# Two banks in turn for layer 3's count products, with layer 2's two pairwise sums moved into one bank

## What was changed

The two aggregates of a pair no longer go to banks 0 and 1 but side by side into bank 0. VectorE adds them at the head of the next step, ahead of the one-hots and weightings, after both groups of the pair are done, and TensorE begins a pair only after both adds of the pair before. Bank 1, so freed, takes every second unit of layer 3, and a unit waits for the add of the unit before last.

```diff
@@ layout
         FIRST_UNIT = 2
+        UNIT_BANK = (7, 1)
@@ VectorE, fused_step
             def fused_step(i, s, starts):
+                for a in pair_at(i, s, LAG + 1):
+                    dve.wait_ge(s_agg, i * TURN + (a // 2 * 2 + 2))
+                    if within(i, a, 1):
+                        dve.wait_ge(s_aad, i * TURN + a)
+                    w = ACC[:, bass.ds(starts[a + (12 if not isinstance(i, int) or i > 0 else 0)], P)]
+                    nc.vector.tensor_tensor(w, w, PS[:, 0, a % 2 * P:(a % 2 + 1) * P], ALU.add).then_inc(s_aad, 1)
                 for a in pair_at(i, s, LAG):
...
                     nc.vector.tensor_tensor(m, m, PS[:, 2 + par, :], ALU.max).then_inc(s_lk, 1)
-                for a in pair_at(i, s, LAG + 1):
-                    dve.wait_ge(s_agg, i * TURN + (a + 1))
-                    if within(i, a, 1):
-                        dve.wait_ge(s_aad, i * TURN + a)
-                    w = ACC[:, bass.ds(starts[a + (12 if not isinstance(i, int) or i > 0 else 0)], P)]
-                    nc.vector.tensor_tensor(w, w, PS[:, a % 2, 0:P], ALU.add).then_inc(s_aad, 1)
...
                     w = A3[:, u * WIDTH3:(u + 1) * WIDTH3]
-                    nc.vector.tensor_tensor(w, w, PS[:, 7, 0:WIDTH3], ALU.add).then_inc(s_da, 1)
+                    nc.vector.tensor_tensor(w, w, PS[:, UNIT_BANK[u % 2], 0:WIDTH3], ALU.add).then_inc(s_da, 1)
@@ TensorE, fused_step
                     pe.wait_ge(s_wgt, i * TURN + (a + 1))
-                    if within(i, a, 2):
-                        pe.wait_ge(s_aad, i * TURN + (a - 1))
+                    if a % 2 == 0 and within(i, a, 2):
+                        pe.wait_ge(s_aad, i * TURN + a)
                     for k in range(GT):
-                        last = nc.tensor.matmul(PS[:, a % 2, 0:P], ring(a % TURN)[:, k, :], OH[:, (a % 2) * GT + k, :], start=k == 0, stop=k == GT - 1)
+                        last = nc.tensor.matmul(PS[:, 0, a % 2 * P:(a % 2 + 1) * P], ring(a % TURN)[:, k, :], OH[:, (a % 2) * GT + k, :], start=k == 0, stop=k == GT - 1)
...
-                    pe.wait_ge(s_da, g * UNITS3 + (u + ADDED))
-                    to = PS[:, 7, 0:WIDTH3].rearrange("p (c d) -> p c d", d=CH)
+                    pe.wait_ge(s_da, g * UNITS3 + (u + ADDED - 1))
+                    to = PS[:, UNIT_BANK[u % 2], 0:WIDTH3].rearrange("p (c d) -> p c d", d=CH)
```

## The program it belongs to

```python
# layer 2
x_i = h_l[tgt]; x_j = h_r[src]
e = jnp.sum(jax.nn.leaky_relu(x_i + x_j, 0.2) * att, axis=-1)
seg_max = jax.ops.segment_max(e, tgt, num_segments=num_nodes)
exp_e = jnp.exp(e - seg_max[tgt])
seg_sum = jax.ops.segment_sum(exp_e, tgt, num_segments=num_nodes)
alpha = exp_e / jnp.clip(seg_sum[tgt], 1e-16)
out = jax.ops.segment_sum(x_j * alpha[..., None], tgt, num_segments=num_nodes) + bias
# layer 3
norm = dinv[src] * dinv[dst]
agg = jax.ops.segment_sum((x @ W)[src] * norm[:, None], dst, num_segments=n)
out = relu(relu(agg + b) @ W_ln.T + x)
```

## Baseline

| what | value |
|---|---|
| time, median of 3 (range) | 3314.4 us (3310.19 to 3321.29) |
| the profiled execution's own time / its span | 3322.74 us / 3320.9 us |
| TensorE matmul busy, whole span | 2841.8 us (86%) |
| VectorE busy | 1934.0 us (58%) |
| ScalarE busy | 1293.1 us (39%) |
| GpSimd busy | 2010.7 us (61%) |
| granted TensorE clock, mean | 0.932 |

### Profiler output for the unedited kernel

The page is one execution under the profiler, slowest core; times in us unless marked ns, Lnnn a source line. Parts: engine busy times, 40 slices in busy tenths (PEclk is TensorE's granted clock), DMA queues, the critical chain, the costliest instruction groups (busy, mean ns, idle before and its releaser), DMA issues.

```text
span 3320.9 us, 66534 instructions
## 1 busy us (share of the span) xinstructions
PE 2841.8 (86%) x18215; PEld 2251.7 (68%) x18216; DVE 1934.0 (58%) x3785; ACT 1293.1 (39%) x3028; POOL 2010.7 (61%) x1949
## 2 busy tenths in 40 slices
PE   5898998898999985999968878888888888888888
PEld 2777777777777774898847666666666665666554
DVE  6676777777777755333340466556555555555554
ACT  3444444444444435100053445334333433343313
POOL 3677777777777771777702777565556464646500
PEclk8999989999999987999987899999999999999999
DMA  5455555555545543777704446555555554555534
GB/s 141 129 164 170 162 170 162 162 169 161 172 162 172 163 146 90 199 212 206 202 1 128 131 120 166 144 151 140 147 141 149 143 148 134 155 140 147 143 100 136
DMA packets 510091, 496.06 MB, mean 149 GB/s; under 512 B 50029, under 2 KB 438087, under 8 KB 509831
## 3 DMA queue, kind: packets, MB, share of 16 engines
q1 hardware_dynamic: 431128, 286.66, 30.3%
q0 software_dynamic: 61568, 126.21, 14.6%
q10 hardware_dynamic: 17264, 81.73, 6.2%
HBM read 396.32 MB, written 98.09 MB: 149 GB/s over the span
## 4 chain that ended last, share of the span: by engine, by line
PE 32%; DVE 5%; issue 5%; ACT 3%; DMA 2%; POOL 2%; DVEq 1%; ACTq 0%; SPq 0%; POOLq 0%
PE PS L2725 11%; PE PS L2712 5%; PE PS L2664 5%; PE PS L2667 5%; ACT MSG L1297 2%; PE PS L2675 2%; DVE AD L2131 2%; POOL HT L1007 1%; PE PS L2747 1%; DMA HT<-table,IDX 1%; DVE AD L2097 1%; PE PS L2554 1%; DMA table<-G 0%; DVE MSG L2091 0%; PE PS L2764 0%
## 5 line engine op out<-in xcount | busy, mean ns | idle before, releaser
L942 POOL DMA_INDIRECT G<-table,IDX x832 | 908.9, 1092 | 287.8 <-issue 269.6
L1007 POOL DMA_INDIRECT HT<-table,IDX x624 | 613.5, 983 | 329.9 <-issue 195.0
L2419 PE MATMUL PS<-EL 128*128 128x196 bf16 x3200 | 611.5, 360 | 16.9 <-DVE EL L1841 16.5
L1163 ACT CAST HT<-PS 128x392 bf16<-128x392 f32 x800 | 388.1, 485 | 518.4 <-PE PS L2419 516.3
L2419 PEld LDWEIGHTS PS<-EL 128*128 x3200 | 452.4, 145 | 125.2 <-issue 35.8
L2725 PE MATMUL PS<-H,rels 128*128 128x448 bf16 x1232 | 358.1, 374 | 121.2 <-DVE AD L2131 119.4
L2387 PE MATMUL PS<-OH,MSG 128*128 128x128 f32 x1664 | 362.2, 302 | 105.7 <-ACT MSG L1157 73.2
L1297 ACT ACTIVATE MSG<-PS 128x512 f32<-128x512 f32 x208 | 124.2, 597 | 787.4 <-PE PS L2667 781.6
L1007 POOL DMA_INDIRECT G<-table,IDX x208 | 205.6, 988 | 336.2 <-issue 173.4
L2091 DVE TENSOR_TENSOR MSG<-MSG,PS 128x512 f32<-128x512 f32 x208 | 142.7, 687 | 429.0 <-ACT MSG L1297 423.4
L2387 PEld LDWEIGHTS PS<-OH,MSG 128*128 128x128 f32 x1664 | 287.9, 213 | 145.7 <-issue 73.9
(11 more groups left out here) (279 smaller groups left out, 4706.4 us busy)
## 6 DMA issues: line engine op xcount, KB each, us to landing
counts<-HT ACTq DMA_DIRECT2D x100, 784.0 KB
H<-counts SPq DMA_DIRECT2D x154, 448.0 KB, 4.2
HT<-counts SPq DMA_DIRECT2D x119, 448.0 KB, 3.6
EA<-dst_line SPq DMA_DIRECT2D x208, 256.0 KB
EA<-in_edge_attr_dram SPq DMA_DIRECT2D x207, 256.0 KB
G<-table,IDX POOLq DMA_INDIRECT x1300
EA<-hl_table SPq DMA_DIRECT2D x208, 64.0 KB
HT<-table,IDX POOLq DMA_INDIRECT x624
```

Of the source, the lines that this page charges most:

```text
L942: nc.gpsimd.indirect_dma_start(G[:, slot, :], None, (table[0], table[2])[n], bass.IndirectOffsetOnAxis(IDX[:, slot:slot + 1], 0)).then_inc ...
L1007: nc.gpsimd.indirect_dma_start(ring(s)[:, k, :], None, table[2], bass.IndirectOffsetOnAxis(IDX[:, at:at + 1], 0)).then_inc(s_gath[s % RING ...
L1163: nc.scalar.copy(STAGE[:, cc % 2, :, pair * 2 * DW:(pair + 1) * 2 * DW].rearrange("p b (w d) -> p b w d", w=2), PS[:, 4 + pair % 4, 0:2 * ...
L2419: last = nc.tensor.matmul(to, rows_here, KEY[:, pair % 4, :, 2 * w + k], start=k == 0, stop=k == 1)
```

## Expected

TensorE was taken to set the pace in layer 2's loop; of about 165 us of removable waits a fifth would return, leaving 130 us: 3314 - 130 = 3184 us, predicted as 3185 us, range 3150 to 3240 us.

## Timing with the edit

New time over old: 0.9378, so faster.

| | before | after |
|---|---|---|
| time, median (range) | 3313.24 us (3310.19 to 3321.29) | 3109.63 us (3100.43 to 3113.62) |
| profiled span | 3320.9 us | 3108.8 us |
| TensorE busy, whole span | 2841.8 us (86%) | 2792.3 us (90%) |
| granted TensorE clock, mean | 0.932 | 0.941 |

The ratio is 0.9378, with a 95% interval of 0.9359 to 0.9397: 204 us less, against a forecast of 130 us and outside the range of 3150 to 3240 us.

A forecast was written before the change was run, and what follows sets the result against it.

The forecast's parts named there:

- which waits go: Layer 2's loop: TensorE's waits for VectorE's adds, 101.5 us at layer 3's units and 47.4 us at the pair's aggregation, would go.
- nothing else takes over the pace: Layer 2's loop: VectorE, busy 594.6 us, and GpSimd, 572 us of 1040, would not become the pace at 890 us.
- the adds at the head of VectorE's step cost TensorE nothing: Pair steps: readiness comes 3.3 us after a pair's products, while TensorE has some 5 us of work, so aggregation should not wait.
- The strongest case for a slower kernel: VectorE's step: every pair's weights late, 1.8 us for 104 pair steps, 187 us, ending near 3370 us; chance of slower 0.04.
- the term of the waits: Layer 2's loop: removable TensorE idle time, 149 us in the 1040, about 165 us over the loop; 130 us expected net.
- a fifth coming back as other waits: Layer 2's loop: a fifth of the ceiling returns as TensorE waits for softmax shares and ScalarE's one-hots, leaving 130 us.
- the term of the clock: Layer 2's loop: the prediction quoted TensorE's granted clock, 0.95 to 0.96, but claimed no gain from it.

## Afterwards

### Why the prediction named the main cause and missed the size

**What the time came from.** The main cause is that TensorE, which paces layer 2's loop, no longer waits for VectorE to empty the bank it writes next. In the loop its idle time fell from 195.5 us to 39.2 us, 156 us of the 212 us between the two profiled executions. The other 56 us are busy time. Some 40 us of it is the clock: the same matmuls ran faster, because without these waits TensorE's granted clock in the loop was 0.99, where it had been 0.96, and (1 - 0.96) x 1248 = 50 us lost to the lower level became (1 - 0.99) x 1036 = 10 us (the distance of the mean clock from 1.00, times the stretch). The rest, some 16 us, fits the ends of matmuls: those ahead of a wait show their whole length, some 0.14 us that otherwise lies under the next one, and TensorE's waits in the loop went from 164 to 39, which makes some 17 us. Both shares are estimates from the traces.

**Right: which waits go, and that nothing else takes over the pace.** Before, layer 3's units waited 119.4 us for the add of the unit before, and the pair's aggregation 56.4 us for the pairwise add, over the whole loop. After, both are zero. GpSimd (660 us busy of 1036) and VectorE (713 us) had been put down as too idle to become the pace, and they did not: TensorE is busy 98% of the middle of the loop.

**Right: the adds at the head of VectorE's step cost TensorE nothing.** The strongest case for a slower kernel was that VectorE, held there by both products of the last pair, would deliver the weights late (about 3370 us). VectorE does wait there, 35.4 us over the loop, and TensorE never waits for the pair's one-hots or weighted rows in turn, since a unit, the sums and the logits lie between.

**Too small: the term of the waits.** It was put at 165 us with a fifth coming back as other waits, 130 us net. The two waits were 119.4 + 56.4 = 176 us over the loop, and of other waits only one grew by much, that for the softmax shares, to 17.9 us, a tenth. Net idle time saved: 156 us.

**Missing: the term of the clock.** This is the step that failed most. The prediction took TensorE's busy time of 887 us in 1040 us as fixed, because no work was removed. It quoted the granted clock of 0.95 to 0.96 for the same stretches and put no price on it. The trace of the kernel before had the price: behind 15 of 18 waits of 2.38 us, a unit of 12 products took 3.6 to 4.5 us instead of 2.27 us, in the slowest case with 0.37 us from product to product instead of 0.19 us, at a granted clock of 0.50. A clock of 0.96 between two levels of 1.0 and 0.5 means that 8% of the stretch ran at the lower one, and running all of it at the higher would save some 0.04 x 1040 = 42 us, an estimate. Added to the forecast of 130 us this gives 172 us, so 3142 us. The idle time at its measured 156 us and the busy time at 56 us make the whole 212 us between the profiles.

That the faster products come from the clock, and not from less contention with VectorE or the DMA, is shown by filling the old kernel's waits with matmuls that nobody reads. None of VectorE's adds was moved, the DMA share of the loop stayed (0.54 against 0.52), the clock in the loop rose from 0.96 to 0.99, the unit's products fell from 374 to 354 ns in the mean, and the kernel took 3281.68 us, 38 us less than the kernel before beside it (3319.46 us), although TensorE had 106.5 us more to do. The unit's products alone took 36 us less there, and 37 us less in the changed kernel. That the other 16 us are the ends of matmuls was not shown by a run.

The Trainium skill ("TensorE: Matmul & The Clock Gate", section "HAM oscillation — how this bites in real kernels") describes a kernel whose TensorE falls back to the lower clock in each wait and so begins the work behind it slowly, and prices this by the time at that level times (1 - 1.2/2.4). By that rule 8% of 1248 us would cost some 50 us and the 2% of 1036 us left after the change some 10 us, an estimate. The traces agree with the price, as the kernel with its waits filled gained 38 us at a clock of 0.99; but here the lower level did not come behind every wait.

**The two parts need each other.** With only the adds moved ahead (all units in one bank) the kernel took 3250.01 us, 69 us less than before; with only the second bank (the adds behind the max, the pair in its shared bank) 3278.37 us, 41 us less. Together they gave 204 us. (Each is held against the kernel before as run beside it, 3319.46 us for the two parts and 3313.24 us for the whole.) Each part alone leaves the other's wait, 112.1 us of the units or 84.7 us of the aggregation, and with it a granted clock of 0.97 or 0.92; and the second bank alone pays a longer wait at the aggregation (84.7 us instead of 56.4 us), since the two groups then share a bank and the next pair waits for both adds. TensorE's idle time nearly adds up: 62 us less with the adds moved, 77 us less with the second bank, 156 us less with both. Its busy time does not: 20 us less, 33 us more, and 56 us less with both. So most of what the two gain only together is busy time, and the clock makes most of it: 0.97 and 0.92 with one part each, 0.99 with both.

Why VectorE's adds wait for both groups of the pair at all, though they read different columns, is told by the Trainium skill ("PSUM — Partial Sum Buffer", section "PSUM bank collisions raise a hardware error"): two engines on the same partitions of one bank at one time raise an error, so banks are guarded whole. No run here shows it, and it was not tried.

### What to carry to other kernels

Where TensorE sets the pace and waits for another engine to empty a bank, price two things from the profile: the wait itself, and the matmuls behind it, by the granted clock of that stretch; here the second was about a fifth of the gain (some 40 of 212 us). A wait that is left can keep the clock low, so here two waits on the same engine were worth more removed together (204 us) than one by one (69 + 41 us). And an add that frees a bank is worth trying at the head of its engine's step, ahead of work that nobody waits for yet (69 us here).

### What the runs showed of the hardware that was not expected

- Less waiting can go with a lower clock. With the adds behind the max TensorE idled 119 us in the loop, against 195.5 us in the kernel before, yet the granted clock was 0.92 against 0.96. There, waits of 1.15 to 1.60 us stood ahead of the aggregation in 65 pair steps, and behind 51 of them it took 2.44 to 3.65 us, behind the others 2.02 to 2.05 us. In the kernel before, waits of 0.73 to 0.91 us stood at the same place 57 times and the aggregation took 2.02 to 2.05 us behind each; behind eight longer waits, of 1.12 to 1.45 us, it took 3.22 to 3.61 us five times and 2.05 us three times. The sum of the idle time did not tell the clock here, and one wait's length alone did not either: 1.45 us was followed once by 2.05 us and once by 3.22 us.
- Fp32 matmuls in the waits whose results nobody reads, 836 instructions and 106.5 us of them, made the kernel before 1.1% faster (ratio 0.9889, 0.9865 to 0.9913).
